# First layer's expert rows listed by one-hot products and gathered, instead of scattered; its expert loop unrolled, with the down product one expert later

## The chip, the cores and the metric

One core of one Trainium2 chip. The number that counts is the device time of one execution, in microseconds (us). Matmuls run on TensorE (PE, its weight loads as PEld), evacuations and small vector work on VectorE (DVE) and ScalarE (ACT); GpSimd (POOL) issues the indirect DMAs and does some element work; SyncE (SP) issues the plain DMAs. Each engine runs its own instruction list in order, and the lists meet only in semaphores.

## The reference

Two layers, each a cross attention and a mixture of experts, on 8 sequences of 512 tokens (T = 4096) of width 256, all in float32:

```
x = x + tanh(g_xattn[0]) * attention0(layernorm(x), ctx)      # causal, 16 heads of 16
x = x + tanh(g_ffn[0])   * experts0(layernorm(x))             # 32 experts, top 8, capacity 256
x = x + tanh(g_xattn[1]) * attention1(layernorm(x), ctx)
x = x + tanh(g_ffn[1])   * experts1(layernorm(x))             # 8 experts, top 2, capacity 1024

def experts0(x):                       # x: T x 256
    probs = softmax(x @ gate_weight.T)             # T x 32
    topw, topi = top_k(probs, 8);  topw /= topw.sum(-1)
    pos = running count of each expert's choices, in order of tokens
    buf[e, pos] = x of that token, for pos < 256   # 32 x 256 x 256, the rest dropped
    gate, up = split(buf @ gate_up_proj[e].T)      # 192 each
    eo = (silu(gate) * up) @ down_proj[e].T
    return sum over a token's 8 choices of topw * eo[e, pos]
```

## The kernel before

The program runs its stages one behind another: `constants`, `attention` for layer 0, `experts0`, `attention` for layer 1, `experts1`. The change touches the first three.

`attention` is one software pipeline over the 8 sequences ("items"), written out without a loop. An iteration has 64 steps u. In iteration `it`, the score products, exponentials and value products of item `it` run beside the row maxima of item `it + 1`, and beside projections and norms of items up to `it + 3`; item `it - 1` is projected, normalised and routed. The table `TRIPS` says at which step TensorE does which small job in one of two work banks, for which item: for instance `25: ("o", 0, 0, 0, 0)`. TensorE and VectorE run through the same 64 steps; the maxima use two banks (`mxb`), so TensorE can be about two steps ahead of VectorE.

The routing of an item is a chain of small VectorE operations (`route`, links 0 to 15) at steps 45 to 60 of the following iteration. It ends in `idx`: for each token and each of its 8 choices the row `256 * expert + pos` of a DRAM array `rows0` of 8192 rows. A row (`rowb`) holds the normalised token (256 values), its number and its 32 gate weights. One iteration later again, GpSimd issues 32 indirect DMAs for the item (`scatter`, L993), each of which writes 128 token rows to their places. GpSimd's list of one iteration is: `low` q (L980), 4 scatters, `norm1`, `rest` k (L976), 4 scatters, `low` k, 8 scatters, `norm2` (L985, L987: the reciprocal root that VectorE's `norm2_apply`, L818, waits for at step 31), 16 scatters, `rest` q. The last item's 32 scatters come in an iteration in which nothing else is left. Rows that no token fills must hold a harmless token number, so SP copies an empty block over all of `rows0` first, and over two spare areas (L515 to L517, seven copies of 1156 KB, one of `rows1`, two of 1 MB, all at the end of iteration -1).

`experts0` is a loop over pairs of experts. SP loads weights and the expert's 256 rows (L1063 to L1066) when the gates of the expert before have been read. TensorE's list per expert is `up(e)` (L1109), `turn(e+1)` (transposes of the rows, L1087, of the gate-up weights, L1094, and of the down weights, L1098), `down_(e)` (L1119). VectorE: `hidden(e)`, evacuations of `turn(e+1)`, `result(e)` (L1182), then `gates(e+1)` (L1168, L1169), which waits until the accumulating DMAs of expert e-1 have landed. GpSimd's `add(e)` (two L1207) waits for the landing of `add(e-1)` and for `result(e)`, and adds the 256 result rows to the residual in DRAM by token number:

```
wait_apart(pool, s["added"], at(16 * TILES, b, 0), s["passed"])
wait_apart(pool, s["y_done"], at(1, b, 1), s["passed"])
```

Rows, transposed weights and results have two buffers each, the hidden layer one.

Of the kernel before, what the change touches and what calls it, by code (L numbers as in the profile page):

```python
# [13 lines left out]
P = 128  # L14
B, S, D = 8, 512, 256
T = B * S
# [18 lines left out]
W0 = D + 1 + E0  # L35
# [67 lines left out]
def constants(c, g_xattn, g_ffn, rows0, rows1, x1, x3):  # L103
# [17 lines left out]
    c.spares = (rows1[0:SPARE, :], x1[T:T + SPARE, :], x3[T:T + SPARE, :])  # L121
    with ExitStack() as tmp:
        ii = sb(c, tmp, "ii", [P, 256], I32)
        empty = sb(c, tmp, "empty", [P, SPARE // P, W0])
# [5 lines left out]
        @block.sync  # L130
        def _(sp):
            sp.dma_start(c.gates[:, 0:2], g_xattn.partition_broadcast(P)).then_inc(gate_in, 16)
            sp.dma_start(c.gates[:, 2:4], g_ffn.partition_broadcast(P)).then_inc(gate_in, 16)
            sp.wait_ge(empty_set, 2)
            sp.dma_start(rows0[0:SPARE, :].rearrange("(t p) w -> p t w", p=P), empty[:, :, :]).then_inc(empty_out, 16)
            sp.wait_ge(empty_out, 16)
# [7 lines left out]
        def _(dve):  # L144
# [8 lines left out]
            dve.tensor_copy(c.key0[:, :], ii[:, 8:8 + E0])  # L153
            dve.tensor_copy(c.key1[:, :, :], ii[:, 40:56].rearrange("p (k e) -> p k e", k=2))
# [6 lines left out]
        def _(pool):  # L161
# [4 lines left out]
                      base=int(NOWHERE1), channel_multiplier=0)  # L166
            pool.iota(ii[:, 56:64], pattern=[[1, E1]], base=0, channel_multiplier=0)
# [38 lines left out]
PER_ITEM = {"x": 2, "q": 2, "c": 2, "k": 2, "v": 2, "o": 4, "n": 2, "p": 2, "y": 2, "lg": 1, "rank": 1, "shift": 2}  # L206
# [3 lines left out]
N_LINK = 16  # L210


def attention(c, layer, x_in, ctx_in, mask, wq, bq, wk, bk, wv, bv, wp, bp, wroute, x_out, rows,
              qk_dram, mask_dram, tot0=None):
# [9 lines left out]
    LAST_ROW = SLOTS - 1 if layer == 0 else 2 * SLOTS - 1  # L224
# [5 lines left out]
    with ExitStack() as ctx:  # L230
# [32 lines left out]
        rowb = [t_(f"rowb{i}", [P, NT, W]) for i in range(2)]  # L263
# [10 lines left out]
        idx = [t_(f"idx{i}", [P, NT, 8], U32) for i in range(2)]  # L274
        if layer:
# [9 lines left out]
        with ExitStack() as tmp:  # L285
# [72 lines left out]
            def _(dve):  # L358
# [3 lines left out]
                dve.memset(base[:, :, :], 0.0)  # L362
                dve.wait_ge(b_in, n_b)
# [42 lines left out]
                if layer:  # L406
# [10 lines left out]
                 "rchain", "lg_rdy", "ex_rdy", "sel_rdy", "idx_rdy", "mrdy")  # L417
# [7 lines left out]
        ITERATIONS = range(-3, B + 1)  # L425
# [4 lines left out]
        def bank_of(kind, t):  # L430
            return work[BANK[kind, t]]

# [10 lines left out]
        def _(sp):  # L443
# [42 lines left out]

            load_x(0)
            load_ctx(0)
            load_residual(0)
            for it in ITERATIONS:  # L490
# [22 lines left out]
                if layer == 0 and it == -1:  # L513
                    for at_ in range(SPARE, SLOTS, SPARE):
                        sp.dma_start(rows[at_:at_ + SPARE, :], rows[0:SPARE, :]).then_inc(c.empty0, 16)  # L515
                    for x in c.spares:
                        sp.dma_start(x, rows[0:SPARE, 0:x.shape[1]]).then_inc(c.empty0, 16)  # L517
            sp.wait_ge(s["x_out"], 16 * B)
            if layer == 0:
                sp.wait_ge(c.empty0, 16 * (SLOTS // SPARE - 1 + len(c.spares)))  # L520

        @block.tensor
        def _(pe):
# [9 lines left out]
            def trip(kind, b, t, part):  # L533
# [45 lines left out]
                elif kind == "y":  # L579
                    if t == 0:  # L580
                        pe.wait_ge(s["row_rdy"], b + 1)
                    for i in range(NT):
                        done = pe.transpose(out[:, i * P:(i + 1) * P], rowb[b % 2][:, i, t * P:(t + 1) * P], c.ident[:, :])
# [64 lines left out]
            for it in ITERATIONS:  # L648
                prev, cur, nxt = (item(it, k) for k in range(-1, 2))
                for u in range(STEPS):  # L650
# [8 lines left out]
                    if u in TRIPS:  # L659
                        kind, k, t, part, _ = TRIPS[u]  # L660
                        if item(it, k) is not None:
# [73 lines left out]
        def _(dve):  # L735
# [78 lines left out]
            def norm2_apply(b, i):  # L814
                if i == 0:
                    dve.wait_ge(s["rstd2_rdy"], b + 1)
                    wait(dve, s[f"scat{b % 2}"], 16 * NSCAT * (b // 2))
                last = dve.tensor_scalar(rowb[b % 2][:, i, 0:D], xres[:, i, :], mvb[:, i, 0:1], rstdb[:, i:i + 1],  # L818
# [6 lines left out]
            def route(b, link):  # L825
# [45 lines left out]
                elif link == 8:  # L871
                    dve.tensor_scalar(rowb[b % 2][:, :, D:D + 1], c.tok0[:, :].unsqueeze(2), float(S * b), None, ALU.add)
# [632 lines left out]
```

## Time and profile before

| | us |
|---|---|
| median of 3 runs (lowest to highest) | 2245.69 (2237.83 to 2249.87) |
| the profiled execution | 2247.82 |
| its span in the profile | 2246.1 |

| engine | busy us | share of the span |
|---|---|---|
| PE | 1847.3 | 82% |
| PEld | 1033.0 | 46% |
| DVE | 1076.4 | 48% |
| ACT | 807.3 | 36% |
| POOL | 762.2 | 34% |

The span's times count from its start. Busy shares are averages over stages that have different limits, so each stage is read by itself; a stage whose first and last instruction are known can be cut out of the trace.

### The profile page before, as it was taken

The numbers are of one execution on the slowest core, as the hardware profiler recorded it, in microseconds if no ns is written. First come the engines' busy times: TensorE is split into PE (matmuls) and PEld (weight loads), VectorE is DVE, ScalarE is ACT, GpSimd is POOL, SyncE is SP. The second block draws the span as 40 slices with busy tenths as digits, with TensorE's granted clock in tenths as the row PEclk, the third lists the DMA queues.
The fourth block names the chain that finished last, engine by engine and source line by source line (L and its number), as shares of the span: only waits on it lengthen the run. The fifth ranks groups of instructions, "written<-read, shape, count | busy, mean of one in ns | idle before, by whom it ended". The sixth has DMA issues, their size and how long they took to land. (4 is left out here: it accounts for less than half of the span.)

```text
span 2246.1 us, 30633 instructions
## 1 busy us (share of the span) xinstructions
PE 1847.3 (82%) x10235; PEld 1033.0 (46%) x10235; DVE 1076.4 (48%) x2838; ACT 807.3 (36%) x1652; POOL 762.2 (34%) x669
## 2 busy tenths in 40 slices
PE   2669999998960788783689999999992899999995
PEld 1335555555430555551233444444331466666664
DVE  3556766666620333334487788787831121221211
ACT  1235655555530222220246666666670111111110
POOL 1211267556576233331310133122123233333322
PEclk9889999999975899996899999999996899999998
DMA  3483455323100777773333343233112333333323
GB/s 92 154 247 118 135 178 178 107 77 81 32 20 1 191 192 185 181 184 71 122 103 97 102 136 95 81 122 107 54 42 83 97 75 76 76 73 71 71 31 94
DMA packets 219527, 237.52 MB, mean 106 GB/s; under 512 B 42513, under 2 KB 210240, under 8 KB 218503
## 3 DMA queue, kind: packets, MB, share of 16 engines
q1 hardware_dynamic: 182538, 192.19, 28.4%
q0 software_dynamic: 36864, 43.75, 9.8%
q8 instruction: 68, 1.11, 0.2%
q14 instruction: 57, 0.47, 0.1%
HBM read 164.96 MB, written 130.05 MB: 131 GB/s over the span
## 5 line engine op out<-in xcount | busy, mean ns | idle before, releaser
L763 DVE TENSOR_REDUCE nmx<-mxb 128x1 f32<-128x512 f32 (+3 forms) x1024 | 586.5, 585 | 265.5 <-PE mxb L619 150.1
L671 ACT ACTIVATE pt<-stb 128x512 f32<-128x512 f32 (+3 forms) x1024 | 497.6, 519 | 369.7 <-PE stb L632 203.4
L616 PE MATMUL mxb<-kst,qst 96*128 96x512 bf16 (+4 forms) x1024 | 355.7, 351 | 61.5 <-DVE nmx L763 51.8
L993 POOL DMA_INDIRECT rows<-rowb,idx x320 | 316.5, 989 | 185.6 <-DVE idx L899 93.1
L629 PE MATMUL stb<-qst,kst 99*128 99x512 bf16 (+4 forms) x1024 | 347.3, 346 | 19.8 <-DMA qst<-m3T 17.7
L643 PE MATMUL ob<-pt,va 128*32 128x512 f32 (+3 forms) x2048 | 233.4, 528 | 1.6 <-ACT pt L671 1.1
L1297 PE MATMUL e_h_bank<-e_xT,e_w 128*128 128x512 f32 x512 | 224.7, 597 | 6.1 <-ACT e_xT L1337 5.4
L1311 PE MATMUL e_y_bank<-e_w,e_h 128*128 128x256 f32 x1024 | 226.9, 379 | 0.0
L629 PEld LDWEIGHTS stb<-qst,kst 102*128 102x128 bf16 (+1 forms) x1024 | 99.7, 98 | 257.3 <-ACT pt L671 159.3
L1311 PEld LDWEIGHTS e_y_bank<-e_w,e_h 128*128 128x128 f32 x1024 | 192.9, 190 | 31.8 <-issue 7.2
L976 POOL TENSOR_TENSOR qk<-qk,parts 128x1024 f32<-128x1024 f32 x32 | 68.1, 2129 | 401.5 <-ACT qk L704 216.9
L1451 POOL DMA_INDIRECT x_after_l<-e_y,e_token x64 | 99.6, 1556 | 282.4 <-DVE e_y L1416 267.7
L616 PEld LDWEIGHTS mxb<-kst,qst 99*128 99x128 bf16 (+1 forms) x1024 | 101.5, 99 | 186.1 <-DVE nmx L763 126.2
L1207 POOL DMA_INDIRECT x_after_l<-e_y,e_token x64 | 99.3, 1551 | 201.3 <-issue 95.5
L1297 PEld LDWEIGHTS e_h_bank<-e_xT,e_w 128*128 128x128 f32 x512 | 97.3, 191 | 124.8 <-issue 124.2
L1346 ACT ACTIVATE e_h<-e_h_bank,e_b_e 128x512 f32<-128x512 f32 x64 | 44.0, 687 | 269.3 <-PE e_h_bank L1297 269.3
L1401 DVE TENSOR_SCALAR e_h<-e_h_bank,e_b_e 128x512 f32<-128x512 f32 x64 | 48.1, 751 | 170.8 <-PE e_h_bank L1297 170.8
L1412 DVE TENSOR_TENSOR e_y<-e_y_bank,e_b 128x512 f32<-128x512 f32 x32 | 22.1, 692 | 202.0 <-PE e_y_bank L1311 202.0
L619 PE MATMUL mxb<-hide_max,identb 128*128 128x128 bf16 x512 | 114.8, 225 | 0.0
L632 PE MATMUL stb<-hide_st,identb 128*128 128x128 bf16 x512 | 112.7, 222 | 0.0
L980 POOL TENSOR_TENSOR parts<-qk,parts 128x1024 bf16<-128x1024 f32 x32 | 68.0, 2126 | 108.4 <-DVE parts L758 108.4
L1087 PE MATMUL e_bank<-ident,e_row 128*128 128x128 f32 x128 | 21.3, 290 | 101.1 <-DMA e_row<-rows 101.0
(195 smaller groups left out, 2332.8 us busy)
## 6 DMA issues: line engine op xcount, KB each, us to landing
qk_parts<-parts SPq DMA_DIRECT2D x16, 1536.0 KB, 6.4
qst<-qk_parts SPq DMA_DIRECT2D x384, 64.0 KB, 2.3
kst<-qk_parts SPq DMA_DIRECT2D x384, 64.0 KB, 2.2
rows<-rows SPq DMA_DIRECT2D x16, 1060.0 KB, 6.9
e_w<-in_L_ffn_w SPq DMA_DIRECT2D x16, 1024.0 KB, 7.4
e_row<-rows SPq DMA_DIRECT2D x32, 289.0 KB, 4.9
crow<-in_ctx SPq DMA_DIRECT2D x16, 512.0 KB, 4.1
x_after_l<-xres SPq DMA_DIRECT2D x16, 512.0 KB, 3.3
```

Source lines behind the costliest of these rows:

```text
L616: last = pe.matmul(out[:, 0:nk], qst[par][0:rows_used, h, qt * P:(qt + 1) * P], kst[par][0:rows_used, h, 0:nk], start=True, stop=not causal)
L619: last = pe.matmul(out[:, nk - P:nk], c.identb[:, :], c.hide_max[:, :], start=False, stop=True)
L629: last = pe.matmul(out[:, q0:S], kst[par][0:ROWS, h, kt * P:(kt + 1) * P], qst[par][0:ROWS, h, q0:S], start=True, stop=not causal)
L632: last = pe.matmul(out[:, q0:q0 + P], c.identb[:, :], c.hide_st[:, :], start=False, stop=True)
L643: last = pe.matmul(ob[32 * j:32 * j + 32, q0:S], va[b % 3][:, kt, 4 * g + j, :], pt[:, 4 * (kt % 2) + j, q0:S], start=kt == 0, stop=kt == ...
L671: act.activation(pt[:, u % 8, q_from(kt):S], stb[(STEPS * b + u) % N_ST][:, q_from(kt):S], ACT.Exp, scale=SCALE).then_inc(s["st_free"], 1)
L763: dve.tensor_reduce(nmx[:, qt, h:h + 1], mxb[(STEPS * n + u) % N_MX][:, 0:k_to(qt)], AX.X, ALU.max, negate=True).then_inc(s["max_free"], 1)
L993: pool.indirect_dma_start(rows, bass.IndirectOffsetOnAxis(idx[b % 2][:, i, k:k + 1], 0), rowb[b % 2][:, i, :], None, bounds_check=LAST_ROW ...
L1207: pool.indirect_dma_start(x, bass.IndirectOffsetOnAxis(token[par][:, i:i + 1], 0), y[par][:, i, :], None, bounds_check=T + SPARE - 1, oob_ ...
L1297: last = pe.matmul(hb[q % 4][:, :], w1_s[par][:, ci, k * P:(k + 1) * P], xT[par][:, ci, blk * HALF:(blk + 1) * HALF], start=ci == 0, stop= ...
L1311: last = pe.matmul(yb[t][:, i * D:(i + 1) * D], h[blk][:, k, (2 * t + i) * P:(2 * t + i + 1) * P], w2_s[par][:, k, :], start=k == 0, stop= ...
L1451: pool.indirect_dma_start(x, bass.IndirectOffsetOnAxis(token[par][:, i:i + 1], 0), y[par][:, i, :], None, bounds_check=T + SPARE - 1, oob_ ...
```

## The change

In layer 0 nothing is scattered any more. `idx` is split in its low 7 bits and the 6 above them. For each of 4 token tiles and 8 choices, `one_hot` makes a 128 x 128 one-hot matrix of the low part and a 128 x 64 one of the high part, the latter times the token's place in its tile plus one: 16 `tensor_scalar` operations for a tile. A new trip `list` multiplies them on TensorE, 8 matmuls of 128 x 64 that accumulate, and `enlist` on VectorE adds the result to a table `listed` (128 x 64) with an entry for each of the 8192 slots. At the end two operations turn it into `token`: each slot's token number, or a spare row. GpSimd makes the one-hots of all items but the last, of which it makes tiles 0 and 2 and VectorE tiles 1 and 3. SP stores each item's 512 rows once, in token order, in a DRAM array `table`. The seven fills of `rows0` are gone, and the spare areas are copied one in each of iterations 0 to 3. `rowb` has one buffer instead of two in layer 0.

`experts0` is written out for all 32 experts. The rows of an expert come by two indirect gathers on GpSimd, with three buffers; `down_(e)` comes after `turn(e+2)`; results have three buffers. Its semaphores are cleared, with a barrier, at its end. In layer 1's attention the item's 8 scatters stand in GpSimd's list as 2, 2, 2, 2 instead of 1, 1, 2, 4.

```diff
+    7: ("list", -2, 0, 0, 0), 24: ("list", -2, 1, 0, 1), 30: ("list", -2, 2, 0, 0), 49: ("list", -2, 3, 0, 0),
...
-                if layer == 0 and it == -1:
-                    for at_ in range(SPARE, SLOTS, SPARE):
-                        sp.dma_start(rows[at_:at_ + SPARE, :], rows[0:SPARE, :]).then_inc(c.empty0, 16)
-                    for x in c.spares:
-                        sp.dma_start(x, rows[0:SPARE, 0:x.shape[1]]).then_inc(c.empty0, 16)
+                if layer == 0 and prev is not None:
+                    store_rows(prev)
+                if layer == 0 and 0 <= it < len(c.spares):
+                    dst = c.spares[it]
+                    sp.dma_start(dst, c.blank[0:dst.shape[0], 0:dst.shape[1]]).then_inc(c.empty0, 16)
...
+                elif kind == "list":
+                    dve_made = b == B - 1 and t % 2
+                    pe.wait_ge(s["oh_dve" if dve_made else "oh_pool"], made(b, t))
+                    for k in range(8):
+                        done = pe.matmul(out[:, 0:N_HI], lo1[t % 2][:, k, :], hv[t % 2][:, k, :], start=k == 0, stop=k == 7)
...
+            def enlist(b, t):
+                got = bank_of("list", t)[:, 0:N_HI]
+                at = 4 * b + t
+                dve.wait_ge(full["list"], at + 1)
+                wait(dve, s["lchain"], at)
+                dve.tensor_scalar(part_[:, :], got, 0.0, float(P * at), ALU.is_gt, ALU.mult)
+                dve.tensor_tensor(listed[:, :], got, listed[:, :], ALU.add).then_inc(evac["list"], 1)
+                dve.wait_ge(evac["list"], at + 1)
+                dve.tensor_tensor(listed[:, :], listed[:, :], part_[:, :], ALU.add).then_inc(s["lchain"], 1)
...
+                        if u in (8, 24, 30, 49):
+                            enlist(done, (8, 24, 30, 49).index(u))
...
+            def one_hot(b, t):
+                pool.wait_ge(s["idx_rdy"], b + 1)
+                wait(pool, full["list"], 4 * b + t - 1)
+                for k in range(8):
+                    pool.tensor_scalar(lo1[t % 2][:, k, :], c.lanes[:, :], lo_f[:, t, k:k + 1], None, ALU.is_equal)
+                for k in range(8):
+                    last = pool.tensor_scalar(hv[t % 2][:, k, :], c.lanes[:, 0:N_HI], hi_f[:, t, k:k + 1], c.tok1[:, 0:1],
+                                              ALU.is_equal, ALU.mult)
+                last.then_inc(s["oh_pool"], 1)
...
                 if nn is not None:
                     low(nn, 0)
                 if done is not None:
-                    scatter(done, cut[0], cut[1])
+                    place(done, 0)
...
                 if prev is not None:
                     norm2(prev)
                 if done is not None:
-                    scatter(done, cut[3] if prev is not None else cut[2], cut[4])
+                    place(done, 2)
+                    place(done, 3)
...
+            turn(0)
+            for e in range(E0):
+                up(e)
+                if e + 1 < E0:
+                    turn(e + 1)
+                if e > 0:
+                    down_(e - 1)
+            down_(E0 - 1)
...
+            evac(0)
+            for e in range(E0):
+                if e + 1 < E0:
+                    evac(e + 1)
+                hidden(e)
+                if e > 0:
+                    result(e - 1)
+            result(E0 - 1)
...
+            def gather(e):
+                wait(pool, s["y_done"], e - 2)
+                wait(pool, s["x_full"], e - 2)
+                for i in range(TILES):
+                    pool.indirect_dma_start(row[e % 3][:, i, :], None, table,
+                                            bass.IndirectOffsetOnAxis(token[:, TILES * e + i:TILES * e + i + 1], 0),
+                                            bounds_check=T + CAP0 - 1, oob_is_err=True).then_inc(rows_in[e % 3], 16)
+
+            def add(e):
+                if e > 0:
+                    pool.wait_ge(added[(e - 1) % 2], 16 * TILES * ((e - 1) // 2 + 1))
+                pool.wait_ge(s["y_done"], e + 1)
+                for i in range(TILES):
+                    pool.indirect_dma_start(x, bass.IndirectOffsetOnAxis(token[:, TILES * e + i:TILES * e + i + 1], 0), y[e % 3][:, i, :], None,
+                                            bounds_check=T + SPARE - 1, oob_is_err=True, compute_op=ALU.add).then_inc(added[e % 2], 16)
+
+            gather(0)
+            gather(1)
+            for e in range(E0):
+                if e + 2 < E0:
+                    gather(e + 2)
+                add(e)
```

## Rows read from the trace of the kernel before

**Rows 1.** Stages: busy (count) of PE, PEld, DVE, ACT, POOL, clock, DMA, GB/s.

```profile
264.00:640.00 376.00, 347.72 (x2908) 197.81 (x2904) 243.32 (x757) 207.82 (x493) 235.24 (x226) 0.97 0.35 104
...
732.00:1030.00 298.00, 230.43 (x1088) 162.26 (x1088) 99.95 (x256) 62.15 (x161) 99.29 (x64) 0.94 0.70 178
```

**Rows 2.** Timeline, one expert: start us, us, engine line op, [idle before].

```profile
775.04 0.17 DVE L1168 CAST e_token<-e_row 128x2 uint32<-128x2 f32 x1 [2.94 <-DMA x_after_l<-e_y,e_token]
...
775.35 0.66 PE L1087 MATMUL e_bank<-ident,e_row 128*128 128x128 f32 x4 [1.57 <-DMA e_row<-rows]
...
776.03 1.54 POOL L1207 DMA_INDIRECT x_after_l<-e_y,e_token  x1 [5.09 <-issue]
...
776.93 2.48 PE L1119 MATMUL e_bank<-e_dnT,e_h 128*128 128x256 f32 x8
...
777.88 1.55 POOL L1207 DMA_INDIRECT x_after_l<-e_y,e_token  x1 [0.30 <-issue]
...
779.52 0.99 DVE L1182 TENSOR_SCALAR e_y<-e_bank,e_wcol,gates 128x256 f32<-128x256 f32 x2 [2.27 <-PE e_bank L1119]
...
783.34 0.17 DVE L1168 CAST e_token<-e_row 128x2 uint32<-128x2 f32 x1 [2.82 <-DMA x_after_l<-e_y,e_token]
```

**Rows 3.** Timeline of PE at the first expert, after a long idle time.

```profile
737.97 1.12 PE L1087 MATMUL e_bank<-ident,e_row 128*128 128x128 f32 x4 [64.67 <-DMA e_row<-rows]
...
740.16 1.06 PE L1098 MATMUL e_bank<-ident,e_dn_nat 128*128 128x128 f32 x4
742.04 2.83 PE L1109 MATMUL e_bank<-e_xT,e_guT 128*128 128x256 f32 x12 [0.82 <-ACT e_dnT L1139]
```

**Rows 4.** Timeline: layer 1's first gathers, first transposes of their rows.

```profile
1744.85 1.01 POOL L1443 DMA_INDIRECT e_row<-rows,e_gidx_e  x1 [0.30 <-issue]
...
1747.75 1.12 PE L1284 MATMUL e_x_bank<-ident,e_row 128*128 128x128 f32 x4 [35.44 <-DMA e_row<-rows,e_gidx_e]
```

**Rows 5.** POOL timeline: last scatter of attention 0, first add.

```profile
723.15 0.97 POOL L993 DMA_INDIRECT rows<-rowb,idx  x1 [0.30 <-issue]
750.65 1.60 POOL L1207 DMA_INDIRECT x_after_l<-e_y,e_token  x1 [26.53 <-DVE e_y L1182]
```

**Rows 6.** Timeline of DVE at the end of the last item's routing.

```profile
675.81 0.18 DVE L899 TENSOR_SCALAR idx<-k 128x32 uint32<-128x32 f32 x1
```

**Rows 7.** Timelines of SP and then PE around the fills.

```profile
131.38 26.41 SPq L517 DMA_DIRECT2D x_after_l<-rows  x2
...
171.71 0.61 PE L629 MATMUL stb<-qst,kst 102*128 102x512 bf16 x1 [17.74 <-DMA qst<-m3T]
```

**Rows 8.** Timeline of POOL, DVE, PE, one iteration of attention 0.

```profile
408.12 2.12 POOL L980 TENSOR_TENSOR parts<-qk,parts 128x1024 bf16<-128x1024 f32 x1 [2.90 <-DVE parts L758]
...
411.88 0.60 PE L565 MATMUL work<-ident,oT 128*128 128x128 f32 x4
...
433.92 0.37 DVE L811 BATCH_NORM_AGGREGATE mvb<-st6b 128x2 f32<-128x6 f32 x4
...
435.00 0.23 PE L629 MATMUL stb<-qst,kst 102*128 102x128 bf16 x1
435.06 0.22 PE L632 MATMUL stb<-hide_st,identb 128*128 128x128 bf16 x1
...
440.07 1.04 POOL L987 TENSOR_TENSOR rstdb<-rstdb,mhalf 128x4 f32<-128x4 f32 x1
...
441.81 0.50 PE L616 MATMUL mxb<-kst,qst 99*128 99x384 bf16 x1 [4.22 <-DVE nmx L763]
```

**Rows 9.** POOL timeline at the start: operations on 128 x 128.

```profile
2.15 0.22 POOL L176 MEMSET hide_st<- 128x128 bf16 x1
2.30 0.22 POOL L177 MEMSET hide_max<- 128x128 bf16 x1
...
2.93 0.29 POOL L180 TENSOR_SCALAR_AFFINE_SELECT identb<-identb 128x128 bf16<-128x128 bf16 x1
3.18 0.30 POOL L183 TENSOR_SCALAR_AFFINE_SELECT before<-before 128x128 bf16<-128x128 bf16 x1
```

More of the change, by code:

```diff
@@ L100, in pipeline, with constants @@
     iteration((n_items // 2 - 1, 1), None)
[L103 removed]
+def constants(c, g_xattn, g_ffn, table, rows1, x1, x3):
     nc, ctx = c.nc, c.ctx
@@ L223, in attention @@
     NOWHERE = NOWHERE0 if layer == 0 else NOWHERE1
-    LAST_ROW = SLOTS - 1 if layer == 0 else 2 * SLOTS - 1
+    N_LINK = 18 if layer == 0 else 16
     ROW_MASK = STACK
@@ L262, in attention @@
         rstd, rstdb = t_("rstd", [P, NT]), t_("rstdb", [P, NT])
-        rowb = [t_(f"rowb{i}", [P, NT, W]) for i in range(2)]
+        N_ROW = 2 if layer else 1
+        rowb = [t_(f"rowb{i}", [P, NT, W]) for i in range(N_ROW)]
         lgs, ex, rep = t_("lgs", [P, NT, E]), t_("ex", [P, NT, E]), t_("rep", [P, NT, E])
@@ L660, in _ @@
                         kind, k, t, part, _ = TRIPS[u]
-                        if item(it, k) is not None:
+                        if item(it, k) is not None and (kind != "list" or layer == 0):
                             trip(kind, item(it, k), t, part)
@@ L896, in route @@
                             last = dve.tensor_reduce(k8[:, :, k], pos[:, k, :, :], AX.X, ALU.max)
-                else:
+                elif link == 15 and layer:
                     wait(dve, s[f"scat{b % 2}"], 16 * NSCAT * (b // 2))
@@ L908, in _ @@
                         maxima(nxt, u)
+                    if layer == 0 and done is not None:
+                        if u in (7, 30) and done == B - 1:
+                            one_hot(done, (7, 30).index(u) * 2 + 1)
+                        if u in (8, 24, 30, 49):
+                            enlist(done, (8, 24, 30, 49).index(u))
                     if u < 3 and cur is not None:
@@ L951, in _ @@
                         normalise(cur, 2)
-                    if 56 <= u < 61 and prev is not None:
+                    if 56 <= u < 45 + N_LINK and prev is not None:
                         route(prev, u - 45)
+            if token is not None:
+                dve.wait_ge(s["lchain"], 4 * B)
+                dve.scalar_tensor_tensor(out=part_[:, :], in0=listed[:, :], scalar=0.0, in1=c.spare1[:, :],
+                                         op0=ALU.is_equal, op1=ALU.mult).then_inc(s["lchain"], 1)
+                dve.wait_ge(s["lchain"], 4 * B + 1)
+                dve.scalar_tensor_tensor(out=token[:, :], in0=listed[:, :], scalar=-1.0, in1=part_[:, :],
+                                         op0=ALU.add, op1=ALU.add).then_inc(s["lchain"], 1)
             if tot0 is not None:
@@ L1017, in _, with experts0 @@
                 if done is not None:
-                    scatter(done, cut[3] if prev is not None else cut[2], cut[4])
+                    place(done, 2)
+                    place(done, 3)
                 if n3 is not None:
                     rest(n3, 0)
-            for par in range(2):
-                pool.wait_ge(s[f"scat{par}"], 16 * NSCAT * (B // 2))
-def experts0(c, rows, gate_up, down, x, rows_next):
+            if layer:
+                for par in range(2):
+                    pool.wait_ge(s[f"scat{par}"], 16 * NSCAT * (B // 2))
+def experts0(c, table, gate_up, down, x, rows_next, token):
     nc = c.nc
@@ L1473, in program @@
         flat = lambda ap: ap.rearrange("b s d -> (b s) d")
-        constants(c, a["g_xattn"], a["g_ffn"], rows0, rows1, x1, x3)
+        constants(c, a["g_xattn"], a["g_ffn"], table, rows1, x1, x3)
+        token = sb(c, ctx, "token0", [P, SLOTS // P], U32)
         pre = "L0_xattn_"
```

311 lines of the change are left out of this document (166 added, 145 removed), and 1 row of the table TRIPS.

## The prediction

> **What bounds the kernel now.** I read the busy shares by stage first, then the timelines of the stages that the diff touches, and last the waits inside them. Attention 0 is bound by TensorE: it is busy 347.7 of 376.0 us in the body [rows 1]. Two things interrupt it: one stop of 17.7 us for a DMA behind the fills, and one of 4.2 us in most iterations [rows 7, 8]. Then nothing but scatters runs: the routing's last result stands at 675.99, the last scatter ends at 724.12, 48.1 us later [rows 5, 6].
>
> The expert stage takes 298 us and keeps TensorE busy for only 230 of them [rows 1]. In steady state the accumulating DMAs set its pace. Two adds are issued from 776.03 to 779.43, VectorE sees the previous pair landed at 775.04 and this one at 783.34. So there are 3.4 us of issue, 3.9 us of landing and 1.0 us until GpSimd goes on, 8.3 us in all; over the stage it is about 8.5 us an expert. The expert's rows arrive in time: TensorE starts its transposes 0.3 us after the landing [rows 2]. SP loads them by itself, and GpSimd has nothing to do but add. This is what the change alters.
>
> **The new order of the expert stage.** I follow one result through the four lists. On GpSimd `gather(e+2)` stands directly behind `add(e-1)`. Its rows are what `turn(e+2)` waits for on TensorE. `down_(e)` stands behind `turn(e+2)` in TensorE's list, and `result(e)` behind the evacuations of `turn(e+2)` in VectorE's. `add(e)` waits for `result(e)`. So from one add to the next there is a closed ring:
>
> add(e-1) issued, gather(e+2) issued, rows landed, turn(e+2), down_(e), result(e), add(e).
>
> The down product "one expert later" doesn't need the rows of e+2 for its data, but stands behind them. Before, rows came from SP and no such ring existed. The third buffer does not open it, because the gather isn't issued before add(e-1), which waits for result(e-1). Priced from rows, in us:
>
> - GpSimd goes on after a wait: 0.5. The rows show 1.0 in the old loop (775.04 to 776.03), with register work that the written-out form lacks, and 0.3 between DMAs that wait for nothing [rows 2].
> - Two adds: 3.4 [rows 2]; the gap to the gathers 0.3.
> - Two gathers: not in this stage's trace; layer 1's are 1.01 each with 0.30 between them [rows 4], so 2.3.
> - Landing: that last gather ended at 1745.86, the transposes of its rows started at 1747.75: 1.9 [rows 4]. The adds ahead of it in GpSimd's queue land 3.9 after their issue, and the gathers end 2.6 after it; so both bounds agree near 4.2 after the adds.
> - turn(e+2): 775.35 to 776.93 is 1.6 at the full clock [rows 2]; after an idle time 737.97 to 741.22 is 3.2 [rows 3]. TensorE will be idle for about half of each period: `up`, `turn` and `down_` are 2.8 + 1.6 + 2.5 = 6.9 us. I take 3.2, the row after idleness, and 2.5 for `down_` [rows 2], since the stage's first `up` is at full speed again at 742.04 [rows 3].
> - Two result operations after the product and the semaphore: 1.1 [rows 2].
>
> Sum 15.2 us an expert instead of 8.5. If the clock never falls it is 13.6, or 13.3 with 0.2 less after the wait; if `down_` runs at half speed too, 17.7.
>
> What the row at 737.97 shows (half speed after a long pause, full speed some 4 us later) is what the Trainium skill says in "TensorE: Matmul & The Clock Gate", section "HAM oscillation — how this bites in real kernels": a TensorE that waits for a DMA between bursts is throttled in the pause, and every burst starts at half rate. By that rule 15.2 to 17.7 would be the period; if it didn't hold here, 13.6.
>
> Everything else is hidden in this ring: `up(e+2)` runs after `down_(e)` while GpSimd issues, and SP's weights are a full expert ahead. The stage: three gathers of two (8.6 with 0.8 for the first), landing 1.9, turn, down and result 6.8, wait 0.5, so add(0) starts at 17.8; 29 periods up to add(29); two of 3.4 + 3.9 + 0.4 = 7.7 without a gather; issue and landing of the last, 7.3. Together 40.5 + 29 x 15.2 = 481, plus 1 to the next stage, instead of 298: **+184**. Bounds: 13.3 gives +129, 17.7 gives +257. The clearing of semaphores and a barrier at its end are priced by the end of attention 0, which has both: 724.12 plus a landing of about 3 to the new stage at 732 [rows 1, 5] is 5; the old expert stage needed 1 after its landing. **+3**, bounds 0 and 5.
>
> **Attention 0.** The fills go. SP was held for 26.4 us in its last two copies, and the score product waited 17.7 us for a transfer that stands behind them [rows 7]. **-18**; at least -10, if the spare copy of 1 MB or a later transfer stops it as well.
>
> Scatters become one-hots. `norm2` is in time then: VectorE's wait for it stopped TensorE for 4.2 us [rows 8] in 5 iterations. But TensorE now waits for the one-hots. GpSimd's price for one isn't in the trace. The nearest rows are the selections on 128 x 128, which follow each other in 0.25, and fills of the same size in 0.15 [rows 9]; the far end is the two-input subtraction, 2.12 for 1024 elements, by elements 0.27, plus a start of 0.23, 0.5 [rows 8]. I take 0.25: 4.0 us for a tile, bounds 2.3 and 8. Tile 0 starts when `low` ends, 410.24, and is ready at 414.2; step 7 is at 411.9 (just before the `o` job of step 8): a wait of 2.4. Tile 2 starts behind `norm2`, which now begins when VectorE has its input at 434.3 and takes 1.3: ready at 439.6. Step 30 of TensorE ends at 435.0: a wait of 4.6 [rows 8]. VectorE stands in `enlist` for the same time, with the maxima queued behind it; ScalarE runs dry. Tiles 1 and 3 have 4 us and more of slack. The 32 matmuls cost 0.06 each, as the pair at 435.00 and 435.06: 1.9. Sum for an iteration: -4.2 + 2.4 + 4.6 + 1.9 = +4.7, for 6 iterations **+30** (one of them had no stop to lose); bounds +8 (0.15) and +76 (0.5). The splitting links and `enlist` cost VectorE some 3 us an item, beside TensorE, which is busier.
>
> The tail: 48.1 us of scatters become three links (0.7), tile 0 on GpSimd beside tile 1 on VectorE (4.0), product and enlisting (1), tiles 2 and 3 likewise (4.0 + 1.5), the last two operations 0.4: 11.6. **-37**, bounds -40 and -28. `table` stores and the start's extra constants lie beside other work. Layer 1's order of scatters leaves the same 4 ahead of `norm2`: nothing.
>
> **Sum.** -18 + 30 - 37 + 184 + 3 = +162. On the profiled execution, 2247.8 (2.1 above the median shown), this is **2410**.
>
> **Rivals.**
>
> *The whole ring is cold or contended.* `down_` at half speed too, or gathers that land late beside the weights and the fills (DMA share 0.70 in the stage now [rows 1]): 17.7 instead of 15.2, 2483. For it: TensorE's pauses in every period. Against: at the first expert the clock was back after 4 us. Chance 0.15.
>
> *One-hots are slow on GpSimd.* At 0.5 us each TensorE waits 6.4 and 8.6 us in an iteration: +46 more, 2456, or beyond if a scalar from memory costs more. Chance 0.10.
>
> *The gathers are hidden* and the stage gets faster. GpSimd does issue the gather while the add ahead is landing; if the result of e were ready when that add lands, the period would be the adds' own 7.7, and the stage 25 + 32 x 7.7 = 271: 2248 - 27 + 3 - 25 = 2199. For it: the 1.0 us of loop work goes. Against: result(e) would have to come 1.7 us after the gathers' issue, and the rows give 1.9 + 3.2 + 2.5 + 1.1. It decides for "faster" below a period of (298 - 1 + 22 - 40.5) / 29 = 9.6 us. Chance 0.05.
>
> My forecast, the ring at 13.3 to 16.5 us, has 0.70.
>
> **How the numbers follow.** Low end: period 13.3 and the low bounds in attention 0: 2248 + 129 - 18 + 8 - 40 + 0 = 2327. High end: 2483 with a little more in attention 0, 2490; what is left out is the fast case and the far ends. Slower by over 0.5% (about what this kernel's runs can tell from no change) has 0.94, faster 0.04, within 0.5% 0.02.
>
> **What would show it.** In the new profile: adds of one expert 15 us behind those of the expert before, instead of 8.5; on TensorE the longest idle time before the transposes of the gathered rows, ended by the gather's DMA, some 7 us each time; the product `down_` at once behind the transposes; a granted clock well under the stage's 0.94. In attention 0: waits of TensorE for one-hots of GpSimd at two places of an iteration, no 17.7 us stop near 154, and about 12 us between the last link and the token table. I am wrong if the adds follow each other in under 9.6 us, or if gathers appear in the trace before the add that I put ahead of them.

## The result and the profile after

The changed kernel takes 2570.7 us (median of 10 runs, 2567.6 to 2575.4) where the kernel before took 2250.0 (10 runs beside them, 2237.8 to 2258.3). The ratio is 1.143, 95% interval [1.141, 1.145]: 321 us slower, where I had forecast 162 slower and at most 240 or so. The sign and the mechanisms were right; the sizes of the one-hots, of the ring and of the stage's head were not.

The time by stage, from windows of the two profiled executions, whose spans differ by 324 us (the forecast's figures are mine, from its sum):

| | before | after | difference | forecast |
|---|---|---|---|---|
| attention 0, to the last routing link | 676.0 | 786.0 | +110 | +12 (fills -18, one-hots +30) |
| from there to the expert stage | 56 | 24 | -32 | -37 |
| expert stage | 298 | 542.6 | +244 | +187 |
| everything behind it | | | +1 | 0 |

Busy time by window of the kernel after, in the columns of [rows 1]:

```profile
264.00:756.00 492.00, 372.92 (x3044) 214.85 (x3042) 253.95 (x828) 201.99 (x476) 272.79 (x432) 0.86 0.22 67
810.00:1352.60 542.60, 338.75 (x1088) 237.38 (x1088) 92.79 (x192) 62.09 (x161) 170.69 (x128) 0.66 0.41 98
```

The second row answers to the 298.00 row of [rows 1]. TensorE has the same 1088 matmuls there, and they take 339 us instead of 230, because the granted clock is 0.66 instead of 0.94. GpSimd's busy time rises by only 71 us, for 64 gathers. So most of the 244 us are nobody's work: they are waits in a ring, and a clock that falls in them.

One expert of the changed kernel, its timeline (weight loads and evacuations left out):

```profile
1041.50 1.09 POOL L1284 DMA_INDIRECT e_row<-table,token  x1 [0.30 <-issue]
1042.89 1.06 POOL L1284 DMA_INDIRECT e_row<-table,token  x1 [0.30 <-issue]
...
1045.87 1.12 PE L1179 MATMUL e_bank<-ident,e_row 128*128 128x128 f32 x4 [7.29 <-DMA e_row<-table,token]
...
1048.91 4.51 PE L1213 MATMUL e_bank<-e_dnT,e_h 128*128 128x256 f32 x8
...
1053.46 0.99 DVE L1265 TENSOR_SCALAR e_y<-e_bank,e_row,gates 128x256 f32<-128x256 f32 x2 [3.95 <-PE e_bank L1213]
1055.33 1.62 POOL L1293 DMA_INDIRECT x_after_l<-e_y,token  x1 [11.38 <-DVE e_y L1265]
...
1057.25 1.57 POOL L1293 DMA_INDIRECT x_after_l<-e_y,token  x1 [0.30 <-issue]
...
1059.13 1.09 POOL L1284 DMA_INDIRECT e_row<-table,token  x1 [0.30 <-issue]
```

This is the forecast's ring, link by link: two gathers; 1.9 us after them the transposes, which ended an idle time of 7.29 (forecast: some 7); the down product right behind them; the result; then GpSimd, idle for 11.38, issues the adds. Only the down product's 4.51 us stands out: in [rows 2] the same 8 matmuls took 2.48. In the next expert it takes 3.39:

```profile
1066.59 3.39 PE L1213 MATMUL e_bank<-e_dnT,e_h 128*128 128x256 f32 x8
```

From 875 us on the two kinds take turns. In windows around these two products, in the columns of [rows 1], the granted clock is 0.50 of full speed in the first and 0.71 in the second:

```profile
1048.90:1053.40 4.50, 4.50 (x11) 1.90 (x9) 0.61 (x2) 0.65 (x2) 0.00 (x0) 0.50 0.74 206
1066.60:1069.90 3.30, 3.30 (x9) 1.42 (x8) 0.60 (x2) 0.65 (x2) 0.00 (x0) 0.71 0.38 110
```

The distance from one result to the next is 17.6 and 16.5 us by turns. From the first result (833.35) to the thirtieth (1326.70) it is 17.0 on average. The last two distances, where no gather stands in the ring any more, are 7.4 and 3.7, and with them the average of all 31 is 16.3.

Attention 0, TensorE's `list` products of one item (tiles 0, 1, 2, 3), then the end of the routing:

```profile
438.97 0.59 PE L638 MATMUL work<-hv,lo 128*128 128x64 bf16 x8 [7.71 <-POOL hv L1090]
...
461.58 0.39 PE L638 MATMUL work<-hv,lo 128*128 128x64 bf16 x8 [1.94 <-POOL hv L1090]
...
477.84 0.58 PE L638 MATMUL work<-hv,lo 128*128 128x64 bf16 x8 [9.94 <-POOL hv L1090]
...
497.72 0.39 PE L638 MATMUL work<-hv,lo 128*128 128x64 bf16 x8
```

```profile
L1088 POOL TENSOR_SCALAR lo<-lanes,lo_f 128x128 bf16<-128x128 bf16 x240 | 141.9, 609 | 64.2 <-DVE hi_f L955 63.3
L1090 POOL TENSOR_SCALAR hv<-lanes,hi_f,tok 128x64 bf16<-128x64 bf16 x240 | 136.6, 590 | 0.0
L638 PE MATMUL work<-hv,lo 128*128 128x64 bf16 x256 | 16.3, 221 | 149.2 <-POOL hv L1090 147.2
```

```profile
786.03 0.17 DVE L955 CAST hi_f<-hi_u 128x32 f32<-128x32 uint32 x1
786.24 1.54 DVE L964 TENSOR_SCALAR lo<-lanes,lo_f 128x128 bf16<-128x128 bf16 x8
...
805.93 0.59 PE L638 MATMUL work<-hv,lo 128*128 128x64 bf16 x8 [9.15 <-POOL hv L1090]
...
808.52 0.22 DVE L1040 SCALAR_TENSOR_TENSOR token<-listed,part__0 128x64 uint32<-128x64 f32 x1
```

The first and third wait are the two that the forecast names, at steps 7 and 30, and tile 1 has a small one; tile 3 has none. The same product of the next item starts at 527.73: an iteration takes 88.8 us, where from 401.77 to 471.99 it took 70.2 before (the last routing link of two items). Over the stage TensorE waits 147 us for one-hots. The groups give the cause: one one-hot costs GpSimd about 0.6 us, whether it is 128 or 64 wide, so a tile costs 9.1 (forecast 4.0). The stop of 17.7 us [rows 7] and those of 4.2 [rows 8] are gone. After the last link VectorE has its first eight in 1.54, and TensorE waits for GpSimd's twice more; the token table is there 22.7 us after the link (forecast 11.6).

### The profile page after: what moved, and what is told of

Its sections match the earlier page's. It is cut to its first block and busy times, and to the rows that moved or that the text cites. A ratio compares the mean times of both kernels' runs of the same rounds, so it can differ in the third digit from the quotient of the medians.

```text
span 2570.1 us, 30483 instructions
## 1 busy us (share of the span) xinstructions
PE 1985.0 (77%) x10491; PEld 1128.5 (44%) x10491; DVE 1098.9 (43%) x2932; ACT 808.2 (31%) x1652; POOL 858.8 (33%) x960
## 5 line engine op out<-in xcount | busy, mean ns | idle before, releaser
L1293 POOL DMA_INDIRECT x_after_l<-e_y,token x64 | 102.1, 1596 | 345.1 <-DVE e_y L1265 320.6
L1540 POOL DMA_INDIRECT x_after_l<-e_y,e_token x64 | 99.5, 1554 | 282.2 <-DVE e_y L1505 267.5
L1179 PE MATMUL e_bank<-ident,e_row 128*128 128x128 f32 x128 | 34.7, 424 | 189.4 <-DMA e_row<-table,token 189.4
L1088 POOL TENSOR_SCALAR lo<-lanes,lo_f 128x128 bf16<-128x128 bf16 x240 | 141.9, 609 | 64.2 <-DVE hi_f L955 63.3
L1250 DVE COPY e_xT<-e_bank 128x512 f32<-128x512 f32 x32 | 22.1, 692 | 313.0 <-PE e_bank L1179 313.0
L1090 POOL TENSOR_SCALAR hv<-lanes,hi_f,tok 128x64 bf16<-128x64 bf16 x240 | 136.6, 590 | 0.0
L638 PE MATMUL work<-hv,lo 128*128 128x64 bf16 x256 | 16.3, 221 | 149.2 <-POOL hv L1090 147.2
L1203 PE MATMUL e_bank<-e_xT,e_guT 128*128 128x256 f32 x384 | 126.2, 496 | 1.0 <-DVE e_h L1259 1.0
L1213 PE MATMUL e_bank<-e_dnT,e_h 128*128 128x256 f32 (+1 forms) x256 | 120.6, 593 | 1.2 <-DVE e_y L1265 1.2
```

Of the source, the lines that this page charges most:

```text
L1088: pool.tensor_scalar(lo1[t % 2][:, k, :], c.lanes[:, :], lo_f[:, t, k:k + 1], None, ALU.is_equal)
L1090: last = pool.tensor_scalar(hv[t % 2][:, k, :], c.lanes[:, 0:N_HI], hi_f[:, t, k:k + 1], c.tok1[:, 0:1], ALU.is_equal, ALU.mult)
L1203: last = pe.matmul(out, guT[par][:, ci, q, :], xT[par][:, ci, :], start=ci == 0, stop=ci == NC - 1)
L1213: last = pe.matmul(y_b[:, i * D:(i + 1) * D], h[e % 2][0:n_f, f, i * P:(i + 1) * P], dnT[e % 3][0:n_f, f, :], start=f == 0, stop=f == 1)
L1293: pool.indirect_dma_start(x, bass.IndirectOffsetOnAxis(token[:, TILES * e + i:TILES * e + i + 1], 0), y[e % 3][:, i, :], None, bounds_chec ...
```

## The experiments

The kernel before ran on the same chip beside each group: 2247.5 us with the first four, 2250.7 with the next four, 2250.8 with the last three. Each starts from the changed kernel (2570.7). The period of an experiment is the average of all 31 distances between results, so it stands against the 16.3 of the changed kernel, and against 8.7 of the kernel before.

### 1. The ring: the down product at its old place

```diff
                 if e + 1 < E0:
                     turn(e + 1)
-                if e > 0:
-                    down_(e - 1)
+                down_(e)
...
                 hidden(e)
-                if e > 0:
-                    result(e - 1)
+                result(e)
```

> The changed kernel, with the down product of expert e directly behind the transposes of e+1 (and its result on VectorE behind hidden(e)), as it stood before the change; everything else stays. The ring theory says that down(e) waited for rows whose gather stands behind add(e-1); now it waits for rows whose gather stands behind add(e-2), so the ring spans two experts. Its length (about 16.3 us in the changed kernel, with a cold TensorE) is then spread over two, 8.1 us, and the adds' own chain (3.5 us of issue, 3.9 landing, up to 0.9 to go on) gives 7.7 to 8.3. Expected: adds of one expert 7.7 to 8.5 us behind those before, the expert stage at 270 to 300 us instead of 542.6, the kernel at 2300 to 2340. The rival, that gathers on GpSimd are themselves dear (their issue and landing delay the adds or the rows whatever the order), says a period of 12 us or more and over 2430. A second rival, that the cold clock is the main thing and stays, says a period over 9.5.

Measured: 2367.8 (2362.7 to 2368.9), ratio 1.053 [1.050, 1.057]. The results follow each other in 10.0 us instead of 16.3. The ring is there; but the period is not the 7.7 to 8.5 of the adds, and the time missed the expected range by 28 us. The second rival, a clock that stays low, had named a period over 9.5. In part it is right: the stage's granted clock is 0.85, between 0.66 and 0.94. Experiments 7 and 9 look at the rest.

### 2. The ring: a fourth row buffer

```diff
-        row = some(3, "row", [P, TILES, W0])
+        row = some(4, "row", [P, TILES, W0])
...
-                if e + 2 < E0:
-                    gather(e + 2)
+                if e + 3 < E0:
+                    gather(e + 3)
```

> The changed kernel with four row buffers, and gather(e+3) instead of gather(e+2) ahead of add(e); the late down product stays. If the ring is the cause, this opens it as well as an earlier down product does: gather(e+2) stands behind add(e-2), period 7.7 to 8.5 us, kernel at 2300 to 2340. If the late down product is dear in itself (its buffers, the order on VectorE), the period stays over 12 us and the kernel over 2430.

Measured: 2362.9 (2356.3 to 2367.0), ratio 1.051 [1.048, 1.055]; period 9.6. This too missed what was expected (2300 to 2340, period 7.7 to 8.5), by 23 us. The down product is still one expert later, and 208 us come back. So its lateness by itself is not the main cost; its place behind a gather that waits for the result before it is. With four buffers the lateness still costs about 60 us (experiment 7).

### 3. The clock: work that nobody reads

```diff
                 up(e)
+                if 1 < e < E0 - 1:
+                    for k in range(13):
+                        pe.matmul(bank[7][:, 0:CAP0], guT[e % 2][:, 0, 0, :], xT[e % 2][:, 0, :], start=True, stop=True)
```

> The changed kernel with 13 more products of 128x256 on TensorE per expert, into a bank that nobody reads, between up(e) and turn(e+1), where it only waits for the gathered rows. The idle time there is 7 us and the products take 5.7 at full clock, so they delay nothing. If the clock is a share of the ring's price (turn 3.2 instead of 1.6 us, down 4.5 instead of 2.5), the granted clock of the stage rises from 0.66 to above 0.9, the period falls from 16.3 to 13.5 to 14.2 us, and the kernel gets 65 to 85 us faster, about 2495. If the clock doesn't matter or doesn't rise, the time stays within 10 us of 2570, or grows by the products.

Measured: 2495.8 (2493.1 to 2497.2), ratio 1.111 [1.108, 1.114]: TensorE does more, and the kernel is 75 us faster. Its timeline in one expert (each of these products has two records):

```profile
1025.21 5.78 PE L1222 MATMUL e_bank<-e_xT,e_guT 128*128 128x256 f32 x26
...
1032.66 0.65 PE L1179 MATMUL e_bank<-ident,e_row 128*128 128x128 f32 x4 [1.68 <-DMA e_row<-table,token]
...
1034.24 2.48 PE L1213 MATMUL e_bank<-e_dnT,e_h 128*128 128x256 f32 x8
```

The unread products fill the idle time in front of the transposes, 1.68 us of it are left, and transposes plus down product then take 4.1 us instead of 7.6. The granted clock of the stage is 0.97 instead of 0.66. The period falls to 13.7. Without the two distances at the end, most are 14.1 and the average of the 29 is 14.4, against 17.0 in the changed kernel and the 13.6 that the forecast gave for a clock that never falls. This tells the two parts of the loss apart: the order takes the period from 8.7 to 14.4, the half clock from 14.4 to 17.0. The Trainium skill ("TensorE: Matmul & The Clock Gate", "HAM oscillation — how this bites in real kernels") says of a kernel whose TensorE waits for a DMA before each burst that it is throttled in the wait, so that each burst starts at the low clock. The rows of the changed kernel agree: wherever TensorE waited for gathered rows, their transposes take 1.1 us instead of 0.66. In the page's kernel the burst is shorter than the wait; here it is longer (12.8 us from 1045.87, behind a wait of 7.29), and the down product in it is still cold in every other expert (4.51) and in part in the next (3.39).

### 4. One-hots: all on VectorE, at steps 5, 22, 28, 47

```diff
-                        if u in (7, 30) and done == B - 1:
-                            one_hot(done, (7, 30).index(u) * 2 + 1)
+                        if u in (5, 22, 28, 47):
+                            one_hot(done, (5, 22, 28, 47).index(u))
...
-                elif b < B - 1 or quarter % 2 == 0:
-                    one_hot(b, quarter)
```

> The changed kernel with every one-hot on VectorE (16 operations per tile, 3.4 us there in the last item, against 9.3 us on GpSimd), a few steps ahead of their products. Nothing else moves. If GpSimd's price of 0.58 us for each one-hot is what stretched attention 0, TensorE's waits for one-hots (147 us in all) go, the body gets at least 80 us shorter and the tail 12; kernel at 2460 to 2490. The rival: attention 0 is lengthened by the products and by enlist themselves, or VectorE's extra 13.6 us an item stop the maxima for as long; then less than 40 us are gained.

Measured: 2492.1 (2489.3 to 2497.4), ratio 1.110 [1.107, 1.114], 79 us faster, 2 us beyond the slow end of what was expected (2460 to 2490). The expert stage starts at 733.2 instead of 810.0. TensorE still waits 62 us for VectorE's one-hots: 3.4 us in one piece in front of the row maxima seem to be too much for VectorE as well; experiment 8 makes the pieces smaller.

### 5. One-hots: what an operation costs GpSimd

Unread operations in `constants`, four of each kind back to back, and four of the two-input `tensor_tensor` behind them:

```diff
+            for n, scalar in ((128, fcol), (128, 1.0), (64, 1.0), (64, fcol), (8, fcol), (512, 1.0), (512, fcol)):
+                for k in range(4):
+                    pool.tensor_scalar(probe_b[:, at_:at_ + n], probe_i[:, 0:n], scalar, None, ALU.is_equal)
...
```

> Changed kernel plus 32 unread GpSimd operations in the constants stage, four of each kind one behind another: tensor_scalar is_equal in bfloat16 on 128 columns with a scalar from memory and with an immediate one, 64 columns with either, 8 columns from memory, 512 columns with either, and a tensor_tensor on 128 columns. In the changed kernel's one-hots both widths, 128 and 64, cost 0.58 each. Theory A (a scalar from memory costs a fixed 0.45 or so): 8, 64 and 128 columns from memory all about 0.55, the immediate ones 0.2 to 0.3. Rival B (a fixed price of any tensor_scalar): the immediate ones 0.55 too, and tensor_tensor less. Rival C (price by columns, and 64 wide dearer for its second operation): 8 columns about 0.2, 512 about 2.

This kernel ran once (2585.8 us), and only the prices are read from it.

The groups of GpSimd in that stretch ("tok" marks the scalar from memory):

```profile
L211 POOL TENSOR_SCALAR probe_b<-probe_i,tok 128x512 bf16<-128x512 bf16 x4 | 6.2, 1560 | 0.0
L211 POOL TENSOR_SCALAR probe_b<-probe_i 128x512 bf16<-128x512 bf16 x4 | 5.8, 1486 | 0.0
L211 POOL TENSOR_SCALAR probe_b<-probe_i,tok 128x128 bf16<-128x128 bf16 x4 | 2.4, 600 | 1.2 <-DVE slot_at L168 1.2
L211 POOL TENSOR_SCALAR probe_b<-probe_i 128x128 bf16<-128x128 bf16 x4 | 2.0, 526 | 0.1
L211 POOL TENSOR_SCALAR probe_b<-probe_i,tok 128x64 bf16<-128x64 bf16 x4 | 1.7, 441 | 0.0
L214 POOL TENSOR_TENSOR probe_b<-hide_st,hide_max 128x128 bf16<-128x128 bf16 x4 | 1.6, 421 | 0.0
L211 POOL TENSOR_SCALAR probe_b<-probe_i 128x64 bf16<-128x64 bf16 x4 | 1.3, 366 | 0.0
L211 POOL TENSOR_SCALAR probe_b<-probe_i,tok 128x8 bf16<-128x8 bf16 x4 | 1.2, 310 | 0.0
```

Theory A falls: a scalar from memory costs only 0.07 to 0.08 more. B falls too: 8 columns take 0.31. Rival C, a price by columns, comes nearest (it had 0.2 for 8 and 2 for 512 columns): it is a start of about 0.29 and 2.5 ns a column, (1560 - 600) / 384. That the 64-wide one-hot of the kernel costs 0.59 instead of 0.44 goes with its second operation and second scalar; no run separates these two.

### 6. The fills put back

The seven 1 MB copies again, and the spare areas' at their early place (a 1 MB one on the third array among them; the parts of `table` stay in iterations 0 and 1).

> Changed kernel with the old transfers put back at the end of iteration -1 of attention 0: seven copies of 1 MB, the spare areas of 1 MB and the rest early too. Theory (forecast's term of 18): TensorE stops for about 17 us near 155 again and the time rises by 15 to 20, to 2588. Rival: the stop is absorbed because the one-hots' waits give the slack back, or the fills lie beside other work: within 5 of 2571.

Measured: 2581.0 (2578.7 to 2583.0), ratio 1.148 [1.144, 1.151], 10.3 us slower than without; the two ratios' intervals just touch, so the size is uncertain. The stop is back, but shorter:

```profile
158.91 0.61 PE L675 MATMUL stb<-qst,kst 102*128 102x512 bf16 x1 [11.35 <-DMA qst<-m3T]
```

SP's last two copies now take 17.95 us instead of 26.41 [rows 7]. Neither theory had that size. The time rises by nearly the stop that the trace shows. But the edit puts back less than the kernel before had: its seven copies are of 1060 KB (rows of `rows1`) instead of 1156, and the eighth, of 1060 KB, is missing. That is 9.5 MB instead of 11.2. At the 301 GB/s of the window from 120 to 150 in this run the missing 1.7 MB are some 6 us, an estimate, and the stop is shorter by 6.4. So the 10 us are a lower bound for what the fills cost before.

### 7. Both edits of the expert stage

> Changed kernel, expert stage with both edits: the down product behind the next expert's transposes, and a fourth row buffer with gathers three experts ahead. If what is left in either edit alone (period 10 instead of the adds' own 8) is the ring that each only half opens, the period falls to 8.0 to 8.5 and the time to 2305 to 2325. If it is gathers landing late beside the 1 MB fills of every other expert, three experts ahead hide them too and the same comes out, with TensorE's waits for rows under 10 us in all. If it is the clock, which stays low because TensorE has 7 us of work in 8, the period stays at 9.5 and the time at 2355.

Measured: 2302.4 (2298.9 to 2305.2), ratio 1.023 [1.020, 1.027], period 7.99, a little under what was expected (2305 to 2325, 8.0 to 8.5). The clock did not stay low: with one wait less in the way the stage's row is

```profile
806.20:1086.30 280.10, 224.75 (x1088) 160.56 (x1088) 91.69 (x192) 62.07 (x161) 170.63 (x128) 0.96 0.74 190
```

which is 18 us shorter than the expert stage before. Gathers were not the trouble, nor GpSimd as their issuer: their place in the ring was. This run doesn't tell the half-open ring from gathers that land late beside the 1 MB fills, since three experts ahead hide both; experiment 9 does in part. A stretch of GpSimd's timeline:

```profile
908.81 1.62 POOL L1289 DMA_INDIRECT x_after_l<-e_y,token  x1 [1.79 <-DMA x_after_l<-e_y,token]
...
910.73 1.56 POOL L1289 DMA_INDIRECT x_after_l<-e_y,token  x1 [0.31 <-issue]
...
912.60 1.09 POOL L1280 DMA_INDIRECT e_row<-table,token  x1 [0.30 <-issue]
...
914.00 1.06 POOL L1280 DMA_INDIRECT e_row<-table,token  x1 [0.30 <-DVE e_y L1263]
...
916.68 1.62 POOL L1289 DMA_INDIRECT x_after_l<-e_y,token  x1 [1.63 <-DMA x_after_l<-e_y,token]
```

The gathers fit wholly between the issue of an add and its landing.

### 8. One-hots shared: tiles 0 and 2 on VectorE, in pieces

VectorE makes them four operations at a step (steps 1 to 4 and 24 to 27); GpSimd makes tiles 1 and 3, of the last item only tile 3.

```diff
+                        for t, u0 in ((0, 1), (1, 18), (2, 24)):
+                            if 0 <= u - u0 < 4 and (done == B - 1 or t != 1):
+                                one_hot(done, t, u - u0)
...
-                elif b < B - 1 or quarter % 2 == 0:
+                elif quarter == 3 or (quarter == 1 and b < B - 1):
                     one_hot(b, quarter)
```

> Changed kernel, attention 0 only: the one-hots of tiles 0 and 2 on VectorE, in four parts at steps 1 to 4 and 24 to 27, those of tiles 1 and 3 on GpSimd as now; for the last item tiles 0 to 2 on VectorE and 3 on GpSimd. If the loss in attention 0 is GpSimd's price at two places of the iteration, TensorE's waits for one-hots (147 us) nearly vanish and the stage ends 75 to 95 us earlier, 2475 to 2495. If VectorE is the next bound with 3.4 us a tile, it gives less than with all on VectorE (2492): above 2500.

Measured: 2458.3 (2455.9 to 2461.6), ratio 1.093 [1.090, 1.097]: 112 us faster, more than expected. From 264 on, TensorE waits 35 us for one-hots. The edit changes two things against experiment 4, who makes them and in what pieces; no run separates these. An iteration takes 71.7 us (347.02 to 418.76, the same product of two items), 70.2 before. The expert stage starts at 700.9, 31 us earlier than in the kernel before.

### 9. What was left in the ring: the 1 MB fills

In the first experiment mostly three experts of four took 7.8 to 9.9 us and the fourth 12 to 16. Before the one shown here, SP had issued its 1 MB copy for layer 1's rows right behind a pair of gathers. GpSimd and TensorE there (experiment 1), and SP's copy:

```profile
901.39 1.09 POOL L1280 DMA_INDIRECT e_row<-table,token  x1 [0.30 <-issue]
...
902.79 1.06 POOL L1280 DMA_INDIRECT e_row<-table,token  x1 [0.30 <-issue]
...
903.09 0.50 SPq L1168 DMA_DIRECT2D rows<-rows  x1
...
910.43 1.12 PE L1179 MATMUL e_bank<-ident,e_row 128*128 128x128 f32 x4 [3.97 <-DMA e_row<-table,token]
...
914.13 4.67 PE L1213 MATMUL e_bank<-e_dnT,e_h 128*128 128x256 f32 x8 [0.45 <-DVE e_h L1257]
```

The rows are there 6.6 us after the second gather's end (903.85) instead of 3.0 (895.45 to 898.48), TensorE has been idle for 4 us, and its transposes and down product run at the low clock (granted 0.50 from 910.4 to 918.7). The test is the same kernel with the fills in halves, one for each expert:

```diff
-                if e % 2:
-                    for at_ in itertools.islice(fills, 1):
-                        sp.dma_start(rows_next[at_:at_ + SPARE, :], rows_next[0:SPARE, :])...
+                for at_ in itertools.islice(fills, 1):
+                    sp.dma_start(rows_next[at_:at_ + SPARE // 2, :], rows_next[0:SPARE // 2, :])...
```

> Changed kernel with only the early down product (2368 with whole fills, period 10.0) and the fills in halves. In that run the rows of a gather issued beside a 1 MB fill landed 6.6 us after it instead of 3.0, and TensorE then ran the next expert at half speed. If that is what made its period 10 instead of 8, halves bring it to 8.3 to 9.3 and the time to 2310 to 2345. If the period is set by the clock or by the order alone, it stays at 2360 to 2370.

Measured: 2339.8 (2335.9 to 2345.4), ratio 1.040 [1.037, 1.043], period 9.0: 28 us faster with the same bytes. TensorE still waits for rows, mostly 2 to 3 us, with 1.11 us for the transposes (the low clock) once in its seven such waits between 830 and 1000. So the size of the fills explains about half of the excess over 8; the rest I have not taken apart.

### 10. All together

> Both edits of the expert stage (2302 alone), the one-hots of attention 0 shared between VectorE and GpSimd (2458 alone), and the 1 MB fills of the expert stage in halves, one for each expert. The parts lie in different stages, so they should add up: 2571 - 268 - 112 = 2190, 0.97 of the kernel before; the halves change nothing more where gathers are three experts ahead. Rival: the expert stage depends on where attention 0 leaves the clock, or attention 0's gain is partly lost behind it: 2210 to 2230.

Measured: 2193.1 (2187.1 to 2195.2), ratio 0.975 [0.973, 0.977]: faster than the kernel before, and 378 us faster than the changed one. The parts add up. The period is 7.7, and its windows (attention 0 from 264, expert stage):

```profile
264.00:698.00 434.00, 357.71 (x3054) 207.68 (x3052) 313.22 (x1137) 198.19 (x466) 178.31 (x268) 0.91 0.25 78
698.00:970.50 272.50, 222.46 (x1088) 159.54 (x1088) 91.72 (x192) 62.06 (x161) 170.62 (x128) 0.96 0.78 195
```

> The same with the 1 MB fills whole, as in the changed kernel. With gathers three experts ahead a gather that is late by 4 us behind a fill has 8 us of slack: the same as with halves within 5 us, 2190. If fills held up the adds too, it would be 10 us or more slower than with halves.

Measured with whole fills: 2200.0 (2192.3 to 2205.2), ratio 0.977 [0.974, 0.979], period 8.2. That is more than the 5 us and less than the 10 that the two theories had. The two ratios' intervals overlap, so on the whole time the 7 us are not certain; in the stage the results run over 255 us instead of 239, with three waits of TensorE for rows, the longest 4.7 us, in the stretch 740 to 960.

## Why the prediction was wrong

**Direction and mechanisms: right.** Experiments 1, 2 and 7 show the ring (the first two each open it in part), experiment 3 the clock, experiments 4 and 8 the waits for GpSimd's one-hots. The rival in which the gathers are hidden came true only once their place was changed.

**The step that failed: "I take 0.25: 4.0 us for a tile, bounds 2.3 and 8."** A one-hot costs GpSimd 0.6, a tile 9.1, outside my bounds. I took the selections and fills of [rows 9] as the nearest rows because they have the shape, 128 x 128. They are other operations; experiment 5 prices the compare at 0.60 and a two-input operation of that shape at 0.42. My far end, 0.5, came from the only elementwise arithmetic in the rows [rows 8], and was the better guess for its kind. With 9.1 for a tile the forecast's own arithmetic gives 410.24 + 9.1 - 411.9 = 7.4 and 435.6 + 9.1 - 435.0 = 9.7 for the two waits; measured were 7.7 and 9.9. The wait at tile 1, 1.9, comes only with the slow tiles. An iteration grew by 18.6 instead of 4.7; over the stage, where the fills gave back at least 10, the one-hots cost at least +120 against +30, and the rival with 0.5 each (+76) was short too. It is the largest error, at least 90 of the 159 us.

**The expert period, 15.2: mis-sized by 1.8.** The forecast's period was for the 29 rounds with a gather, and those took 17.0. "2.5 for `down_`, since the stage's first `up` is at full speed again" failed. Gathers (2.45), landing (1.9), adds (3.5), result (1.05) and cold transposes (3.05) were all within 0.2 of the forecast. `down_` took 4.5 in the expert shown: TensorE reached it 3 us after the pause, and the first `up` that I used as evidence started 4.1 after it [rows 3]. GpSimd went on after 0.9 instead of 0.5. That expert's links sum to 17.6. In every other one `down_` took 3.4, and the period 16.5. My rival with "half speed too", 17.7, to which I gave 0.15, is nearer to this than my 15.2. From the first result to the last it costs 48 us more than I had. Why the two kinds of expert take turns no run shows.

**The stage's head: 25.2 instead of 17.8 to the first add.** I wrote "turn, down and result 6.8" for it. In the changed order `down_(0)` stands behind `up(0)`, `turn(1)`, `up(1)` and `turn(2)`; I had counted one turn. That is 7 us for a term of the order that I had described myself.

**Fills: at least -10, against -18**, by experiment 6, which brought back a stop of 11.4 us and not 17.7. I called 10 the least, in case another copy stood in the way; here fewer bytes were put back (9.5 MB of 11.2), so between 10 and 18 the term is open. By as much as it was over 10, the one-hots cost more than 120.

**The tail: -32 instead of -37 (with its barrier).** The price of GpSimd's tiles again, 22.7 instead of 11.6 us to the table. Against it stands a cheaper way into the next stage: 1.3 us from the table to SP's first load, where I let the old 7.8 stand (724.12 to 731.93, the landing of the last scatter in it).

**What nothing here shows:** why the price of a 64-wide one-hot is that of the 128-wide one, and what keeps the period of experiment 9 at 9.0. That in the changed kernel itself the fills made the rows late was not tried; there the row shown has a landing of 1.9, so I expect little.

## What to carry to other kernels

Price an operation by rows of the same operation, not of the same shape; where there are none, the far end of the range has to hold another operation's overhead as well. In a pipeline over several in-order lists write down the closed ring of "stands behind" relations: a prefetch that stands behind a wait for the result it is meant to outrun doesn't prefetch, and one more buffer with an earlier issue (or a consumer that doesn't stand behind it) opens the ring. When a ring leaves TensorE idle in each round, price everything in the burst after the pause at the low clock until a row shows otherwise.

## What the hardware showed unasked

- GpSimd's `tensor_scalar` in bfloat16: about 0.29 us and 2.5 ns a column, 1.56 for 512 columns. VectorE makes the same eight 128-wide one-hots in 1.54 us, 0.19 each. The Trainium skill ("GPSIMD Engine Reference", section "Elementwise — side-by-side cycle accounting") keeps elementwise work on VectorE, with a measured ratio of about 2 for a two-input add. The trace agrees in direction. For this other operation, in bfloat16, its ratio is 0.60 to 0.19 us, or 3, with 128 columns, and 4.45 to 1.93 for the eight of 64 columns, or 2.3.
- Thirteen unread products per expert made the kernel 75 us faster: the clock they kept was worth more than their time.
- Beside a 1 MB copy that SP issued 0.3 us after the start of an expert's second gather, the rows were there 6.6 us after that gather's end instead of 3.0, and TensorE ran the transposes and the down product behind them at the low clock.
